# Pairwise products on Trainium2: the second input tile loaded in two halves, one of them issued behind the third store

**Profile.** How to read it: one execution, slowest core, us unless ns; L and a number is a source line. 1 busy time by engine, 2 the same in 40 slices (tenths; PEclk the granted TensorE clock), 3 DMA queues, 4 the chain that set the end, 5 groups by cost and what they waited for, 6 DMA issues and landing times.

```text
span 103.6 us, 522 instructions; the slowest of 8 cores (102.9 to 103.6 us)
## 1 busy us (share of the span) xinstructions
PE 24.1 (23%) x160; PEld 20.0 (19%) x160; DVE 71.3 (69%) x73; ACT 11.6 (11%) x29; POOL 0.7 (1%) x6
## 2 busy tenths in 40 slices
PE   0489999999900000000000000000000000000000
PEld 0267888888900000000000000000000000000000
DVE  0059999999999999999999999999990000000000
ACT  4134433444220000000000000000000000000000
POOL 2000000000000000000000000000000000000000
DMA  2999999999999999999999999899999981879894
GB/s 73 307 319 344 412 395 360 333 351 374 361 368 339 368 358 348 375 353 326 376 364 366 347 409 335 304 398 334 328 398 326 345 279 53 350 317 422 317 365 183
DMA packets 4178, 34.66 MB, mean 335 GB/s; under 512 B 464, under 2 KB 592, under 8 KB 3024
## 3 DMA queue, kind: packets, MB, share of 16 engines
q1 hardware_dynamic: 4176, 34.64, 93.4%
HBM read 2.13 MB, written 32.51 MB: 334 GB/s over the span
## 4 chain that ended last, share of the span: by engine, by line
DVE 59%; DMA 15%; SPq 0%; issue 0%; DVEq 0%
DVE products L257 59%; DMA out<-products 9%; DMA W_x_sb<-x 6%; SPq L143 0%; DVEq L91 0%
## 5 line engine op out<-in xcount | busy, mean ns | idle before, releaser
L257 DVE TENSOR_TENSOR products<-xw_sb,x_sb 128x64 f32<-128x64 f32 (+23 forms) x38 | 35.8, 1022 | 0.0
L257 DVE TENSOR_TENSOR products<-xw_sb,W_x_sb 128x896 f32<-128x896 f32 (+27 forms) x30 | 31.1, 1118 | 0.0
L190 PE MATMUL xw_ps<-W_x_sb,xT_sb 64*128 64x64 f32 x124 | 15.4, 424 | 0.0
L190 PEld LDWEIGHTS xw_ps<-W_x_sb,xT_sb 64*128 64x128 f32 x124 | 13.9, 324 | 2.6 <-issue 2.3
L257 DVE TENSOR_TENSOR products<-xw_first,W_x_sb 128x960 f32<-128x960 f32 (+3 forms) x5 | 4.6, 965 | 6.4 <-PE xw_first L190 5.3
L220 ACT COPY xw_sb<-xw_ps 128x256 f32<-128x256 f32 (+2 forms) x18 | 5.3, 346 | 9.6 <-PE xw_ps L190 9.6
L213 ACT COPY xT_sb<-xT_ps 128x512 f32<-128x512 f32 (+2 forms) x10 | 5.0, 501 | 7.3 <-PE xT_ps L176 7.3
L176 PE MATMUL xT_ps<-identity,W_x_sb 128*128 128x128 f32 x16 | 4.7, 434 | 4.1 <-DMA W_x_sb<-W_x 3.7
L176 PE MATMUL xT_ps<-identity,x_sb 128*128 128x128 f32 x16 | 4.5, 431 | 0.0
L176 PEld LDWEIGHTS xT_ps<-identity,W_x_sb 128*128 128x128 f32 x16 | 2.8, 213 | 4.6 <-issue 3.7
L176 PEld LDWEIGHTS xT_ps<-identity,x_sb 128*128 128x128 f32 x16 | 2.9, 216 | 0.5
## 6 DMA issues: line engine op xcount, KB each, us to landing
out<-products SPq DMA_DIRECT2D x8, 704.0 KB, 4.0
out<-products SPq DMA_DIRECT2D x2, 2112.0 KB, 14.1
out<-products SPq DMA_DIRECT2D x1, 4160.0 KB, 21.9
out<-products SPq DMA_DIRECT2D x1, 3200.0 KB, 23.3
out<-products SPq DMA_DIRECT2D x1, 2880.0 KB, 18.5
out<-products SPq DMA_DIRECT2D x1, 2368.0 KB, 13.6
out<-products SPq DMA_DIRECT2D x1, 2240.0 KB, 15.1
out<-products SPq DMA_DIRECT2D x1, 1568.0 KB, 10.4
```

Source lines behind the costliest of these rows:

```text
L190: done = nc.tensor.matmul(to, xT_sb[s % 2][rows, m, :], W_sb[rows, :], start=True, stop=True)
L257: last = nc.vector.tensor_tensor(products[:, place:place + n, :], one.to_broadcast([LANES, n, E]), x_sb[t][:, j:j + n, :], ALU.mult)
```

**Timings so far.**

- time, median of 3 runs: 105.44 us (105.37 to 106.33)
- the profiled execution: time: 105.4 us
- the profiled execution: span, slowest of 8 cores: 103.6 us (102.9 to 103.6)
- busy: VectorE / TensorE / ScalarE: 71.3 / 24.1 / 11.6 us
- DMA queue q1: 34.64 MB, 93.4% of 16 engines' span
- HBM read / written: 2.13 / 32.51 MB, 334 GB/s over the span
- issue to landing: 288 KB load of W and x: 2.8 us
- issue to landing: 768 KB load, 1024 KB load: 5.8, 8.3 us

**Computes.**

```python
def _L0_rec_ref(x, W):                       # x: 2048 x 32 x 64, W: 64 x 64, float32
    i_idx, j_idx = jnp.triu_indices(32, k=1) # 496 pairs, i < j
    xw = jnp.einsum('bfe,ed->bfd', x, W)
    return xw[:, i_idx, :] * x[:, j_idx, :]  # 2048 x 496 x 64
```

**Change tried.** The second tile's load is cut at feature 16. The first half stays where the whole load was. The second half is issued by SP right after the third store of the first tile. VectorE and TensorE wait for each half on a semaphore of its own, through `load_of`, which already did this for the first tile. The bytes are the same.

```diff
+HALF = 16
+STORES_AHEAD = 3
...
-    loads = [[(0, FIRST_LOAD), (FIRST_LOAD, F)] if t == 0 else [(0, F)] for t in range(TILES)]
+    loads = [[(0, FIRST_LOAD), (FIRST_LOAD, F)] if t == 0 else [(0, HALF), (HALF, F)] for t in range(TILES)]
...
-                    if (t, n) == (0, 0):
+                    if (t, n) == (0, 0) or (t > 0 and start > 0):
                         continue
                     sp.dma_start(x_sb[t][:, start:end, :], x_tiles[t, :, start:end, :]).then_inc(x_landed[t][n], 16)
...
                     sp.dma_start(out_tiles[t, :, q, :], products[:, q, :]).then_inc(stored[t][c], 16)
+                    if (t, c + 1) == (0, STORES_AHEAD):
+
+                        for tile in range(1, TILES):
+                            sp.dma_start(x_sb[tile][:, HALF:F, :],
+                                         x_tiles[tile, :, HALF:F, :]).then_inc(x_landed[tile][1], 16)
```

**Estimate beforehand.** The prediction took the DMA queue to bound the kernel, with no byte removed. An empty queue of up to 1.2 us, less 0.7 us, gave +0.5 us and so 105.9 us, range 104.9 to 106.8.

**After the run.** Slower: a run takes 2.0% more time than it did.

The changed kernel took 107.79 us (median of 5 runs, 107.16 to 108.8) against 105.44 us of the kernel before (5 runs, 105.05 to 106.33). The ratio is 1.0204, with a 95% interval of 1.0152 to 1.0257: it is about 2% slower. The profiled execution took 107.79 us with a span of 106.0 us on its slowest core (103.5 to 106.0 over the eight). One of the five runs of the changed kernel, 108.8 us, was disturbed and stands outside the ratio, though inside the median.

What follows compares the result with a forecast made beforehand.

Steps and rivals of the forecast that it cites:

- The DMA queue bounds the kernel, and VectorE's end is off the path: Whole kernel: queue share about 1.0 from 2 us on; VectorE's end near 78 us not moved onto the last 25 us.
- A hole opens at about 8 us: After the first store, through at 7.9 us: queue empty up to 1.2 us, as second store's bytes flow from about 9.1.
- the sum: Change in the kernel's time: +1.2 us for the empty queue, - 0.7 us taken off, together +0.5 us.
- The two terms behind it: Near 8 us: +1.2 us of empty queue, and -0.7 us for lagging DMA engines and an earlier VectorE start.
- The 0.7 us taken off again: Against the 1.2 us hole: DMA engines lagging the mean lose less, and an earlier 768 KB load may start VectorE sooner.
- The end is the queue's start, plus 34.64 MB at its rate, plus its holes: Whole kernel: no byte removed; 512 KB, about 1.6 us at 310 to 320 GB/s, leaves the place ahead of the first stores.
- On the other side: Rival, early loads: spread among stores they move faster; with earlier VectorE, 104.4 us; chance of over 1% faster 0.12.
- The 768 KB load may land earlier with less behind it: Early loads: it may land a little earlier, starting VectorE sooner; part of the reasons for the 0.7 us taken off.

**Why the prediction was wrong.**

The prediction was 105.9 us (104.9 to 106.8), with 0.60 for no change; the measured time is 107.79 us, 2% above the kernel before.

**The main cause of the measured outcome is that half of the second tile is now read from HBM behind stores, and in that place each 4 KB of it took 392 ns on average, where the same amount written took 159 ns.** From 11 to 14 us core 0 moved 49, 141 and 179 GB/s with its DMA engines busy, against over 400 before. With the same 512 KB written and not read at the same place, the kernel took 105.8 us, 0.5% above the kernel before. The read is thus worth about 1.6% of the 2.0%, some 1.7 us. It is the place of the read that costs: with both halves ahead of the stores, the same half in the same 4 KB packets took 160 ns a packet. The price differed by core, from 306 ns a packet to 497, and the core with 497 was the slowest one, which sets the time.

Point by point:

- *The DMA queue bounds the kernel, and VectorE's end is off the path.* Right. On core 0 VectorE's work is where it was and ends near 78 us, and the distance of 2.5 us that the queue had before the last seven stores (90.25 against 87.71 us for the first of them) is 2.4 us when the last one lands (105.56 against 103.16 us).
- *A hole opens at about 8 us, because the queue runs out of loads before the second chunk of products is stored.* Right, and the net size came out: the share at 8 to 9 us fell from 0.92 to 0.56 on core 0, the sum had +0.5 us, and the kernel that has the hole without the late read lost 0.5%, which is 0.5 us. The two terms behind it were looser. The hole was put at up to 1.2 us; over the eight cores the engines were idle for 0.75 us between 7 and 10 us, against 0.02 us before. The last packets of the loads ended at 9.7 to 11.2 us before, where the sum had 8.8, and at 7.6 to 8.2 us after, where it had 7.2. The first store was issued at 5.96 us; 5.93, the sum's figure, is the end of its products. The 0.7 us taken off again had reasons but no working, so the match of the net figure is in part luck.
- *The end is the queue's start, plus 34.64 MB at its rate, plus its holes.* This step failed. It took the 512 KB as costing the same wherever they stand, about 1.6 us, so that moving them would be free; behind the stores they took 3.1 us. Ahead of the stores the whole second tile went in 8 packets of 8 KB per engine at 394 ns, 3.15 us. In the changed kernel it took 8 x 180 ns for the first half and 8 x 392 ns for the second, 4.6 us. That is 1.4 us more for the same bytes, and it had no term in the sum.
- *On the other side: loads spread among stores move faster than in one block (309 against 354 GB/s).* Wrong in sign: the load put among the stores moved more slowly. The 309 GB/s was the rate at 8 to 9 us, when the loads were ending, and the 354 that of stores long after; neither is the rate of a load among stores. With 512 KB more read behind the third store, core 0 moved about 250 GB/s; with 512 KB more written there, 410 to 420.
- *The 768 KB load may land earlier with less behind it.* Right, by 0.3 us: over the eight cores the products that wait for it began at 7.05 us on average against 7.36, though on core 0 at 7.04 against 7.03. The three other kernels without the late half at the head of the queue have 7.06 to 7.15 us, the three with all loads ahead 7.24 to 7.69. It can have shortened the hole; it could not shorten the kernel further, as VectorE is off the path.

Other causes were tried. The split alone, with both halves ahead of the stores, took 105.68 against 105.34 us, 0.5% more; the changed kernel shows no such loss by 8 us, where that kernel already had all of its own. With the late half behind the first store, the kernel took 106.44 us, 1.2% slower; a smaller hole stayed there (0.5 us of idle time), so this run alone does not part the two losses. Issued on ScalarE's DMA queue, the late half left the time at 107.58 us, 1.8% slower, so the order in one queue isn't the reason.

The Trainium skill, page "HBM Reference", section "Latency", gives an HBM access as 0.2 us on average and 2 us at high load. The traces are in line with the second figure for the longest packets only: the first sixteen behind the stores took 1.2 to 1.6 us on core 0, and the longest one of the late half on any core 2.4 us, with 0.39 us on average. No run parts a packet's wait from its transfer. The Trainium skill, page "DMA: Bandwidth & Descriptors", section "Issuing engines are not separate DMA queues", says that DMAs from several engines run on the same 16 DMA engines and only save issue time. The run with ScalarE's queue agrees (ratios of 1.0182 and 1.0204).

What stays open is why a read behind stores is slow at all, and why it is dearer in the changed kernel (392 ns a packet) than as an addition to the kernel before (260 ns). One difference in the traces is how far apart the DMA engines of a core are when they reach it: the second store lands on the sixteen engines within 0.3 to 1.1 us in the changed kernel, and within 0.9 to 3.1 us with the extra read. Engines that the hole has brought into step may all begin to read at once, as those of core 0 seem to do near 11.0 us. This is argued, and no run isolates it. Against it stands core 6 of the changed kernel: its engines were the closest together (0.33 us), and its late packets the cheapest (306 ns).

**What to carry to other kernels.**

Where a DMA queue bounds the kernel, do not count a transfer's bytes at the queue's average rate wherever it stands: price it by what stands ahead of it and beside it. In this kernel the same 4 KB reads took 160 ns ahead of the stores and 392 ns behind the third one. Nothing on the critical path waited for the first store, so letting it go earlier gained nothing, and delaying a load only put it among the stores. Before taking work away from the head of a saturated queue, check from the timeline that the next item is ready at the time at which the queue now gets to it.

**What the runs showed of the hardware.**

- In these runs a read behind stores slowed the DMA engines without showing as idle: from 11 to 14 us the engines of core 0 had packets in work all the time, and moved 123 GB/s on average against 411 before. The GB/s column and the time per packet show it; the share does not.
- Reads need not be slower than stores: with the second tile's load split and both halves ahead of the stores, the last 512 KB took 160 ns per 4 KB packet, and 4 KB packets written took 159 to 160 ns.
- Stores alone moved at 410 to 420 GB/s for the first microseconds (415 and 419 GB/s at 11 to 13 us in the kernel with the late half written) and at about 355 GB/s from 20 to 60 us, in all kernels (353 to 359 on every core). Where the read had held the stores up, the fast stretch came later: 411 GB/s at 16 to 18 us on core 0 of the changed kernel, 348 at 15 to 18 us with the half written. So 0.23 of the 0.94 MB came back by itself. The Trainium skill, page "HBM Reference", section "Specifications (TRN2)", gives about 358 GB/s for each core when both of a pair stream and about 425 for one alone. The steady 355 agrees with the first; yet all eight cores moved 403 to 419 GB/s from 11 to 14 us of the kernel before, and what carries them is not shown.
- Two 4 KB packets read take about as long as one of 8 KB (2 x 209 against 394 ns), and yet the split alone cost 0.5%. The 209 is a mean of 259 ns in the first half and 160 in the second.
